# A mixture-of-experts tail: last block counted in four parts, other numbers of buffers, a split list

### What does this kernel compute?

```python
# x: (2, 2048, 512); 4096 tokens; 6 experts, two of them for each token
x = x + xattn(layernorm(x), ctx, ctx, mask, W_out)      # 16 heads, 128 keys
xn = layernorm(x)
q = tanh(einsum('btd,ed->bte', xn, proj_w) / 0.3)
logits = -((6 - einsum('btd,ed->bte', q, anchors)) * 0.5) / clip(routing_temp, 0.1)
w = onehot(top_k(logits, 2)) * softmax(top 2)           # (b, t, 6)
h = gelu(einsum('btd,edh->bteh', xn, w1))               # w1: 6 x 512 x 256
out = x + einsum('bteh,ehd,bte->btd', h, w2, w)         # w2: 6 x 256 x 512
```

### Which lines change?

The last block's routing counts are kept after each of its four token tiles (before: after two and after four), so list two has two classes more, and `TILES_OF` of the last four token tiles is 63, 65, 67, 69 instead of 65, 65, 69, 69. Residuals have 20 places instead of 16, pairs of gathered rows 4 instead of 6. Making list two is split over two slots. SyncE waits for list two ahead of its first row and no longer ahead of the group of four loads that has it. ScalarE copies tiles from the 13th on from PSUM (before: from the 26th on). Three small arrays move to another place in SBUF.

```diff
-    TILES_OF[4 * nblk - 4] = TILES_OF[4 * nblk - 3] = most_tiles(nblk - 0.5)
-    CLASSES = nblk - NB1 + 3
+    TILES_OF[4 * nblk - 4:] = [most_tiles(nblk - 1 + (t + 1) / 4) for t in range(4)]
+    CLASSES = nblk - NB1 + 5
...
-    RY, RX, RD, RW = 6, 16, 4, 4
+    RY, RX, RD, RW = 4, 20, 4, 4
...
-        x2t = sb("x2t", [P, RX, emb])
+        x2t = sb("x2t", [P, 16, emb])
...
         yg = sb("yg", [P, RY, 2, emb])
+        x2u = sb("x2u", [P, RX - 16, emb])
...
-        ONE_Y, BY_ACT = 20, 26
+        ONE_Y, BY_ACT = 20, 13
...
             if c // 4 >= nblk - 2:
-                w = TILES_OF[c] + 9 + c - TILES_OF.index(TILES_OF[c])
-            return w if w < SLOTS and TILES_OF[c] < tiles else None
+                w = TILES_OF[4 * nblk - 8] + 9 + c - (4 * nblk - 8)
+            return w if w < SLOTS and TILES_OF[c] + 8 < SLOTS else None
...
-                    if w <= T1 < w + TPI:
-                        sp.wait_ge(tab_done, 4)
-                    row = rows_from(w)
+                    row = rows_from(w, 0, of_first(w))
...
                         if w == T1:
+                            sp.wait_ge(tab_done, 4)
+                            row = row + rows_from(T1 - k, k, min(TPI, tiles - T1 + k))
                             scattered_all(nblk)
...
-                more = 2 if n == nblk - 1 else 1
-                if more == 2:
+                more = 4 if n == nblk - 1 else 1
+                if more == 4:
-                    nc.vector.tensor_tensor(used[:, n + 1:n + 2, :],
-                                            ps[:, z_bank(n), PL0 + 5 * EXPERTS:PL0 + 6 * EXPERTS].unsqueeze(1),
-                                            used[:, n:n + 1, :], ALU.add).then_inc(half_used, 1)
+                    nc.vector.tensor_tensor(used[:, n + 1:n + 4, :],
+                                            ps[:, z_bank(n), PL0 + 5 * EXPERTS:PL0 + 8 * EXPERTS].rearrange("p (t e) -> p t e", t=3),
+                                            used[:, n:n + 1, :].to_broadcast([P, 3, EXPERTS]), ALU.add).then_inc(half_used, 1)
...
-            def list_of(c, number):
+            def begun_of(c):
...
+            def list_of(c, number):
...
                         first_of_classes()
+                        begun_of(CLASSES)
                     if TPI * i + k == TABLE + 3:
-                        list_of(CLASSES, nblk + 1)
+                        list_of(CLASSES, nblk + 3)
...
-                        for t in range(2):
-                            last = mm(ps[:, b, PL0 + 5 * EXPERTS:PL0 + 6 * EXPERTS], allones[:].bitcast(F32R),
-                                      sel[:, t, :].bitcast(F32R), start=(t == 0), stop=(t == 1))
+                        for t in range(3):
+                            last = mm(ps[:, b, PL0 + (5 + t) * EXPERTS:PL0 + 8 * EXPERTS].rearrange("p (t e) -> p t e", e=EXPERTS),
+                                      allones[:].bitcast(F32R), sel[:, t:t + 1, :].bitcast(F32R).to_broadcast([P, 3 - t, EXPERTS]),
+                                      start=(t == 0), stop=(t == 2))
```

More of the change, by code:

```diff
@@ L129, in xattn_moe @@
         zeros = sb("zeros", [P, emb])
-        used = sb("used", [P, nblk + 2, EXPERTS])
+        used = sb("used", [P, nblk + 4, EXPERTS])
         place = sb("place", [P, nblk * 4, 2])
@@ L267, in xattn_moe @@
         nsoon = sb("nsoon", [P, 1])
-        bound = sb("bound", [P, EXPERTS, PLACES])
-        moveby = sb("moveby", [P, EXPERTS, PLACES])
-        change = sb("change", [P, EXPERTS * PLACES])
         within = sb("within", [P, 2 * 4, EXPERTS * PLACES])
@@ L280, in xattn_moe @@
         hL = sb("hL", [P, 2, halves, P], F32R)
+        bound = sb("bound", [P, EXPERTS, PLACES])
+        moveby = sb("moveby", [P, EXPERTS, PLACES])
+        change = sb("change", [P, EXPERTS * PLACES])
         assert cursor[0] <= x2_base
         cursor[0] = x2_base
-        x2t = sb("x2t", [P, RX, emb])
+        x2t = sb("x2t", [P, 16, emb])
         assert cursor[0] <= mid_base
@@ L503, in xattn_moe, with residual_of @@
         SLOTS = TPI * n_iter
+        def residual_of(c):
+            return x2t[:, c % RX, :] if c % RX < 16 else x2u[:, c % RX - 16, :]
         def put_slot(c):
@@ L607, in scattered_all, with rows_from, of_first @@
                         sp.wait_ge(scattered[p][t], 32 * (blocks // 2))
[L609 to L613, removed]
+            def rows_from(w, a, b):
+                sp.load(row_regs[a:b], tab_row[0:1, w + a:w + b])
+                return [sp.snap(r, min_val=0, max_val=rows - P) for r in row_regs[a:b]]
+            def of_first(w):
+                return T1 - w if w < T1 < w + TPI else min(TPI, tiles - w)
             def load_rows(row, w, p):
@@ L621, in store_out @@
                 after(sp, o_out[c % RD], 16 * (c // RD))
-                sp.dma_start(out_rows[c, :, :], x2t[:, c % RX, :]).then_inc(o_out[c % RD], 16)
+                sp.dma_start(out_rows[c, :, :], residual_of(c)).then_inc(o_out[c % RD], 16)
             def load_residual(c):
@@ L627, in load_residual @@
                 after(sp, x2t_in[c % RD], 16 * (c // RD))
-                sp.dma_start(x2t[:, c % RX, :], x2_rows[c, :, :]).then_inc(x2t_in[c % RD], 16)
+                sp.dma_start(residual_of(c), x2_rows[c, :, :]).then_inc(x2t_in[c % RD], 16)
             scattered_all(NB1)
@@ L632, in _ @@
             sp.wait_ge(out_ready, 4 * INSIDE)
-            row = rows_from(0)
+            row = rows_from(0, 0, TPI)
             for k in range(TPI):
@@ L1237, in places @@
                     dve.wait_ge(half_used, 1)
-                    nc.vector.tensor_copy(tab_pad[:], used[:, nblk + 1, :]).then_inc(pad_ready, 1)
+                    nc.vector.tensor_copy(tab_pad[:], used[:, nblk + 3, :]).then_inc(pad_ready, 1)
             def shares_rows(n):
@@ L1336, in list_of @@
                 tabled(nc.vector.tensor_tensor(prod[:, 0:n], begun[:, 0:n], row_step[:, 0:n], ALU.mult))
+            def list_of(c, number):
+                n = c * EXPERTS
                 tabled(nc.vector.tensor_reduce(lrow[:], prod[:, 0:n], axis=AX.X, op=ALU.add))
@@ L1362, in tiles_of_classes @@
                 dve.wait_ge(used_done, nblk)
-                tabled(nc.vector.tensor_tensor(cnt[:, 0:n, :], used[:, NB1:nblk + 2, :],
+                tabled(nc.vector.tensor_tensor(cnt[:, 0:n, :], used[:, NB1:nblk + 4, :],
                                                used[:, 0:1, :].to_broadcast([P, n, EXPERTS]), ALU.subtract))
@@ L1456, in attention @@
                 if (i, q) == (blk_per_batch + 2, 1):
+                    begun_of(2)
                     list_of(2, NB1)
@@ L1500, in put_together @@
             def put_together(c):
-                x = x2t[:, c % RX, :]
+                x = residual_of(c)
                 dve.wait_ge(x2t_in[c % RD], 16 * (c // RD + 1))
```

### Where does the old version spend its time?

How to read it: one execution, slowest core, us unless ns; L and a number is a source line. 1 busy time by engine, 2 the same in 40 slices (tenths; PEclk the granted TensorE clock), 3 DMA queues, 4 the chain that set the end, 5 groups by cost and what they waited for, 6 DMA issues and landing times.

```text
span 612.2 us, 14281 instructions
## 1 busy us (share of the span) xinstructions
PE 549.1 (90%) x4474; PEld 406.6 (66%) x4474; DVE 422.3 (69%) x905; ACT 346.0 (57%) x668; POOL 308.5 (50%) x438
## 2 busy tenths in 40 slices
PE   5778799999999999999888799998999999999970
PEld 3654445565565555555466788897989999999960
DVE  5776776677687776855989665577973467666654
ACT  4569875777676665566586464443345454554530
POOL 5547764655557666585778240505000444644473
PEclk9889999999999999999998899999999999999995
DMA  6311222233223338464568464659576899999997
GB/s 212 99 54 37 87 87 81 78 104 104 74 85 103 109 101 287 162 228 152 161 214 294 122 215 166 227 192 341 187 234 219 275 388 382 407 407 407 357 300 241
DMA packets 60275, 122.09 MB, mean 199 GB/s; under 512 B 7718, under 2 KB 10790, under 8 KB 60204
## 3 DMA queue, kind: packets, MB, share of 16 engines
q1 hardware_dynamic: 49964, 87.61, 42.4%
q0 software_dynamic: 10240, 33.56, 14.9%
HBM read 67.93 MB, written 53.22 MB: 198 GB/s over the span
## 4 chain that ended last, share of the span: by engine, by line
PE 74%; DVE 9%; issue 6%; ACT 5%; POOL 2%; DMA 2%; POOLq 0%; SPq 0%; DVEq 0%; ACTq 0%
PE ps L1894 5%; PE ps L1896 5%; PE ps L1895 5%; PE ps L1920 5%; PE ps L1922 5%; PE ps L1880 5%; PE ps L1921 5%; PE ps L1815 5%; PE ps L1691 5%; PE ps L1665 4%; PE ps L1693 4%; PE ps L1692 4%; PE ps L1840 3%; PE ps L1639 3%; PE ps L1904 2%
## 5 line engine op out<-in xcount | busy, mean ns | idle before, releaser
L836 POOL DMA_INDIRECT yg<-y_d,y_row x64 | 68.1, 1064 | 112.2 <-DMA y_d<-ysb 61.3
L766 POOL DMA_INDIRECT xs_d<-x,to_row x64 | 66.3, 1035 | 71.2 <-PE ps L1896 35.9
L970 ACT ACTIVATE prob<-ps 128x512 f32<-128x512 f32 x128 | 65.9, 599 | 54.5 <-PE ps L1668 54.5
L1151 DVE TENSOR_REDUCE nmax<-ps 128x4 f32<-128x512 f32 x128 | 79.6, 683 | 24.0 <-PE ps L1639 23.9
L1894 PE MATMUL ps<-w1H,xgH 128*128 x276 | 83.5, 302 | 2.0 <-DVE xgL L1518 2.0
L1896 PE MATMUL ps<-w1L,xgH 128*128 x276 | 77.4, 281 | 0.0
L1895 PE MATMUL ps<-w1H,xgL 128*128 x276 | 77.4, 280 | 0.0
L1518 DVE TENSOR_TENSOR xgL<-ps,xgH 128x512 fp32r<-128x512 f32 x69 | 47.4, 687 | 32.8 <-ACT xgH L1053 32.6
L796 POOL TENSOR_TENSOR atT<-less,raw 128x512 f32<-128x512 f32 x32 | 40.9, 1279 | 40.6 <-issue 33.5
L1920 PE MATMUL ps<-w2H,hH 128*128 x138 | 60.3, 437 | 0.2 <-DVE ysb L1534 0.2
L1053 ACT ACTIVATE xgH<-ps 128x512 fp32r<-128x512 f32 x69 | 41.0, 595 | 24.7 <-PE ps L1880 24.7
(11 more groups left out here) (229 smaller groups left out, 1279.1 us busy)
## 6 DMA issues: line engine op xcount, KB each, us to landing
xg<-xs_d SPq DMA_DIRECT2D x69, 256.0 KB, 4.1
y_d<-ysb SPq DMA_DIRECT2D x69, 256.0 KB, 4.3
xin<-in_x SPq DMA_DIRECT2D x32, 256.0 KB, 2.8
x<-in_x SPq DMA_DIRECT2D x32, 256.0 KB, 3.0
x_d<-x SPq DMA_DIRECT2D x32, 256.0 KB, 2.1
x2t<-x_d SPq DMA_DIRECT2D x32, 256.0 KB, 6.5
out_x<-x2t SPq DMA_DIRECT2D x32, 256.0 KB, 6.8
w1L<-in_L_ffn_w SPq DMA_DIRECT2D x6, 512.0 KB, 7.9
```

The lines of the kernel that those rows point to most:

```text
L766: nc.gpsimd.indirect_dma_start(xs_d, bass.IndirectOffsetOnAxis(ap=to_row[:, n, k, t:t + 1], axis=0), x2[:, n % 4, t, :], None).then_inc(sc ...
L836: nc.gpsimd.indirect_dma_start(yg[:, c % RY, z, :], None, y_d[0:TILES_OF[c] * P, :], bass.IndirectOffsetOnAxis(ap=y_row[:, c, z:z + 1], ax ...
L1151: nc.vector.tensor_reduce(nmax[:, n % 2, :, g * hpg + h], ps[:, token_bank(v, h), :].rearrange("p (t k) -> p t k", t=4), axis=AX.X, op=ALU ...
```

### What were the times without the change?

| what | value |
|---|---|
| time, median of 3 (lowest to highest) | 617.83 us (616.15 to 619.18) |
| the profiled execution's own time | 613.99 us |
| its span | 612.2 us |
| TensorE (PE) busy | 549.1 us, 90% |
| VectorE (DVE) busy | 422.3 us, 69% |
| ScalarE (ACT) busy | 346.0 us, 57% |
| GpSimd (POOL) busy | 308.5 us, 50% |
| moved by DMA | 122.09 MB |

### What did the forecast say?

The prediction took TensorE to bound the expert stage and the tail behind the last matmul to set the end; 0.8 us from list two plus 1.0 us from the tail made 1.8 us, 617.83 to 616.0 us, range 613.0 to 618.9 us.

### What happened to the run time?

Change in run time: -0.38%.

The changed kernel took 616.25 us (median of 20 executions, 611.70 to 618.26), the kernel before beside it 617.32 us (615.14 to 621.96): a ratio of 0.9962 with a 95% interval of 0.9944 to 0.9981, or 2.3 us less by the ratio; the two medians alone differ by 1.07 us. On a second chip it was 0.9924 (0.9889 to 0.9958), 615.88 against 620.46 us.

The account below looks back on a forecast made before the run.

Parts of the forecast that it names:

- Work moved between the engines in that stage is worth nothing but a part of 1.65 us: Expert stage: shifting work among ScalarE, VectorE and queues gains at most part of the 1.65 us TensorE loses between 400 and 440 us.
- The term of 0.8 us: Stage where list two is made: an earlier list may remove TensorE's 1.65 us loss; half was counted, 0.8 us.
- The earlier copies should not hold TensorE: Between 400 and 440 us: ScalarE, busy 15.21 of 40 us, takes the earlier copies without making TensorE wait.
- The tail gives 1.0 us: Behind the last matmul: token tile 30 needs 67 not 69 tiles, so its gather's wait falls from 1.32 to 0.30 us.
- where TensorE does not wait: Four extra residual places move one megabyte of loads earlier, into a stage where TensorE does not wait; no gain was counted.
- The rival of 621 us: Last three gathers: four pairs make them wait for combines, tail grows 4 us, less 0.8 us saved; thought unlikely, slower 0.09.

### Why was the prediction right in its size and wrong in its parts?

The forecast was 616.0 us, within 613.0 to 618.9 us, by a gain of 1.8 us: 0.8 us in the stage where list two is made and 1.0 us behind the last matmul. Measured were 616.25 us and a ratio of 0.9962, 2.3 us.

**The main cause.** VectorE has less to do in the stage where list two is made, so TensorE loses less there behind a stall of ScalarE; this part of the change gives 2.2 us by itself. A second part shortens the end by about 2 us in the traces, and a third part costs time that the sum left out.
- With the copies on ScalarE from tile 13 and the list made in two slots alone, the kernel took 618.30 instead of 620.46 us, 0.9966 with an interval of 0.9946 to 0.9987. Its profile and that of the kernel with other numbers of places alone, which ran on the same chip and is as fast as the kernel before (1.0003), differ by 2.7 us in time and by 2.9 us in the nine slots in which list two is made. ScalarE stalls there (3.73 us in the second profile of the kernel before, 2.34 us in the second of the changed kernel). VectorE, freed of 0.68 us of copying for each tile and with part of the list behind it, catches up sooner; between 405 and 430 us TensorE then loses 1.38 instead of 2.73 us. In two of the five profiles with the copies on VectorE, TensorE also worked at half clock for 3.4 us behind its waits there; in none of the six with the copies on ScalarE did it.
- Which share the copies, the split of the list and the moved wait of SyncE have is not settled. With the copies alone put back the changed kernel took 618.23 us; with the list in one piece, SyncE's wait and the places also put back, 621.35 us on the same chip. With the copies alone put back ScalarE's stall was as long as in the kernel before (3.68 us), and TensorE lost 1.85 us between 405 and 430 us, between the 2.73 and the 1.38 us above. How much comes from the stall itself being shorter with the copies on ScalarE is not settled either.
- With the last gathers waiting for fewer tiles, the stretch from the 67th tile's hidden rows to the end took 25.46 to 25.93 us in all five profiles of kernels that have these waits, and 26.59 to 29.03 us in all five that have the old waits: 25.65 against 27.65 us in the mean. That such waits reach the time was shown by making the last four token tiles wait for all 69 tiles: 6.07 us slower.
- The count in four parts alone gave 1.0030, slower by 0.3%, although its end was short (25.61 us): it lost more in the nine slots in which list two is made (38.30 us, against 33.24 and 34.93 us in the two profiles of the kernel before and 36.63 us with other numbers of places alone). With the copies on ScalarE and the list in two slots as well, these slots took 33.19 and 33.15 us.

**"Work moved between the engines in that stage is worth nothing but a part of 1.65 us": wrong.** This step failed. It took the idle time of TensorE from one execution of 613.99 us, while the 20 executions of that kernel had a median of 617.32 us. In that profile ScalarE had no stall of this kind. Two other profiles of kernels with the old list and copies (the kernel before profiled again, and with other numbers of places alone) lost 2.73 and 2.85 us there, with a ScalarE stall of 3.73 and 3.77 us. The term of 0.8 us was really 2.2 us by the time of the copies, the split list and the moved wait alone.

**"The earlier copies should not hold TensorE": right.** In no profile with copies from tile 13 did TensorE wait for a copy made by ScalarE; with the copies back on VectorE it waited 1.0 us for one.

**"The tail gives 1.0 us": right in mechanism, too small by the traces.** The wait before token tile 30 fell from 1.32 to 0.30 us, as counted. But that wait of 1.32 us was the shortest of the five profiles with the old waits: the four others show 3.15 to 5.62 us. The mean saving at the end is 2.0 us. How much of it arrives in the time is less sure than the trace: with the old waits put back into the changed kernel the ratio stayed at 0.9957 (0.9934 to 0.9980), an interval about as wide as the effect.

**What counting in four parts costs was put at nothing.** By itself it made the kernel slower, 621.35 against 619.65 us, in spite of the shorter end. TensorE waited 3.13 us for one copy in that profile, but the longer list is not shown to be the reason: VectorE stood 3.88 us just before, behind a stall of ScalarE, and made the rest of the list only after that copy. How much of the loss is the longer list stays open. That the total came out as forecast, 1.8 against 2.3 us, is luck in part: two gains were counted too small and a cost was left out.

**The residual places move loads "where TensorE does not wait", and four pairs of gathered rows were the danger: no effect.** Places alone gave 1.0003 (0.9981 to 1.0026), and with the old numbers put back into the changed kernel it did not get slower (0.9910). The rival of 621 us did not come about.

What stays open: why ScalarE stalls there. The trace names no engine of the core as what ended it. In the second profile of the kernel before GpSimd stood as well, 1.26 us, and went on at 419.46 us, 0.24 us behind ScalarE. All six stores of zeros that fill up the experts' areas, 256 KB each, leave within 3.1 us, 2 to 3 us before; but in the first profile of the kernel before they leave within 3.08 us too, and no such stall follows. Instructions are loaded in two queues (41 packets with 0.67 MB and 30 packets with 0.25 MB in the whole execution), but neither moved a packet while ScalarE stood. Of the DMA queues the second profile of the kernel before has these alone between 412.3 and 426.7 us, a stretch that holds the whole stall (415.5 to 419.2 us):

```profile
q1 hardware_dynamic: 1455, 2.63, 53.4%
q0 software_dynamic: 640, 2.10, 37.0%
```

The Trainium skill ("Runtime: NRT & Kernel Launch", section "Instruction fetch mechanics") says that an engine fetches its instructions in blocks of 16 KiB over a DMA queue of its own and that this is mostly hidden. The profile agrees on the size for one of the two queues, 0.67 MB over 41 packets being 16.3 KB each, and not for the other, 0.25 MB over 30 packets being 8.3 KB each; a block that came late for ScalarE the rows above do not show. Open too is why the ratio was 0.9962 on one chip and 0.9924 on another; the intervals overlap.

### What carries over to other kernels?

An idle time read from one profile is that of one execution: set the profiled execution's own time beside the median first, and if it is the fastest of all, the waits in it may be the shortest of all, as here (1.65 us against 2.73 and 2.85 us in one stage, 1.32 us against 3.15 to 5.62 us before one gather). A helper engine that is nearly full may cost little while all goes well, but it has a part in how long the kernel needs to recover from a stall elsewhere; free it in the stage where it has the most to do. And when a wait is put down to a helper engine, look whether that engine was busy before it: here VectorE, which TensorE waited for, had stood still itself. A finer count that lets the last work start earlier can cost more than it gives: try it alone and with the parts that are to pay for it.

### What was not expected of the hardware?

ScalarE stood 2.3 to 3.8 us in the same stage in several profiles, with its operands there and no engine of the core named as the cause (3.77 us with other numbers of places alone, 3.73 us in the second profile of the kernel before, 2.34 us in both profiles of the changed kernel), but not in the first profile of the kernel before. Each of the ten other profiles has a stall of that kind earlier too, 2.3 to 2.5 us, as in the second profile of the kernel before:

```profile
361.79 0.38 ACT L1060 ACTIVATE gel<-ps 128x256 f32<-128x256 f32 x1 [2.43 <-remote]
```

TensorE's clock differs between executions of nearly the same program at the same place: 0.84 against 0.50 in the mean of 335 to 345 us, where TensorE had waited about 2 us for the first tile. The execution at 0.50 was 1.15 us later by the fourth tile. That is half of the gain measured here (2.3 us by the ratio), so two single executions can't show such a gain; 20 of each could.
